# Shared-expert steps moved from ahead of the pair loops to their end

**Trace summary.** The page is one execution under the profiler, slowest core; times in us unless marked ns, Lnnn a source line. Parts: engine busy times, 40 slices in busy tenths (PEclk is TensorE's granted clock), DMA queues, the critical chain, the costliest instruction groups (busy, mean ns, idle before and its releaser), DMA issues.

```text
span 383.9 us, 5964 instructions
## 1 busy us (share of the span) xinstructions
PE 296.3 (77%) x1555; PEld 232.1 (60%) x1559; DVE 248.7 (65%) x809; ACT 170.6 (44%) x511; POOL 110.4 (29%) x123
## 2 busy tenths in 40 slices
PE   2985657879998999992699067789999999999400
PEld 1874445568895777771277045547888887877200
DVE  4899879656563233332984867676777787877357
ACT  2658646643334554440157202125677755554100
POOL 1110310200404424444221000416555106666500
PEclk9996668999999999997599557889999999999855
DMA  8790000495201211123993000103222102222295
GB/s 256 275 406 18 0 0 3 174 435 198 57 1 47 72 47 44 56 70 118 402 410 112 0 0 0 56 2 96 84 83 85 43 1 97 84 83 87 93 353 193
DMA packets 15311, 44.50 MB, mean 116 GB/s; under 512 B 3120, under 2 KB 9520, under 8 KB 14640
## 3 DMA queue, kind: packets, MB, share of 16 engines
q1 hardware_dynamic: 9200, 30.67, 21.1%
q0 software_dynamic: 4608, 12.59, 10.3%
q10 hardware_dynamic: 1472, 0.87, 0.9%
HBM read 34.68 MB, written 9.44 MB: 115 GB/s over the span
## 4 chain that ended last, share of the span: by engine, by line
PE 61%; DVE 25%; DMA 5%; issue 3%; ACT 2%; POOL 2%; DVEq 0%; SPq 0%; ACTq 0%; POOLq 0%
PE bank L1147 47%; PE bank L1144 11%; DVE xr L1042 4%; PE bank L1367 3%; DMA space<-results 3%; DVE amq L700 2%; DMA space<-in_ctxt 2%; POOL results L446 2%; DVE stats L675 1%; DMA results<-space,result_i 1%; DVE space L744 1%; DVE space L751 1%; DVE space L793 1%; DVE space L984 1%; DVE topi L839 1%
## 5 line engine op out<-in xcount | busy, mean ns | idle before, releaser
L1147 PE MATMUL bank<-space 128*128 (+4 forms) x650 | 156.0, 379 | 1.7 <-DVE space L774 1.0
L1147 PEld LDWEIGHTS bank<-space 128*128 128x128 f32 (+1 forms) x650 | 107.5, 181 | 25.8 <-issue 3.3
L439 POOL DMA_INDIRECT space<-ln_rows,token_i x48 | 45.8, 955 | 116.8 <-DVE token_i L903 63.4
L1144 PE MATMUL bank<-cst,space 128*128 128x128 f32 (+1 forms) x285 | 56.0, 286 | 21.4 <-DVE space L991 9.4
L1013 DVE SCALAR_TENSOR_TENSOR space<-space,keep,bank 128x256 f32 x86 | 41.3, 480 | 41.0 <-PE bank L1147 35.0
L446 POOL DMA_INDIRECT results<-space,result_i x48 | 46.8, 976 | 52.2 <-DVE space L1013 49.8
L1144 PEld LDWEIGHTS bank<-cst,space 128*128 128x128 f32 (+1 forms) x285 | 37.6, 145 | 38.0 <-DVE space L991 14.0
L578 ACT ACTIVATE space<-space 128x128 f32<-128x128 f32 x63 | 19.5, 309 | 39.4 <-DVE space L1028 39.4
L1147 PE MATMUL bank<-space,lnT 128*128 128x256 f32 (+1 forms) x128 | 35.9, 410 | 0.0
L596 ACT COPY space<-space 128x256 f32 x86 | 35.4, 412 | 0.1
L1028 DVE TENSOR_SCALAR space<-bank 128x256 f32<-128x256 f32 x63 | 26.7, 424 | 13.5 <-PE bank L1147 10.6
(11 more groups left out here) (182 smaller groups left out, 357.4 us busy)
## 6 DMA issues: line engine op xcount, KB each, us to landing
space<-in_w SPq DMA_DIRECT2D x1, 6528.0 KB, 19.4
space<-in_w SPq DMA_DIRECT2D x1, 6144.0 KB, 19.6
space<-results SPq DMA_DIRECT2D x8, 512.0 KB, 7.5
space<-in_gu SPq DMA_DIRECT2D x1, 3520.0 KB, 11.3
ln_rows<-ln SPq DMA_DIRECT2D x8, 256.0 KB, 11.0
space<-results SPq DMA_DIRECT2D x8, 256.0 KB, 4.9
space<-in_dn0a SPq DMA_DIRECT2D x1, 1408.0 KB, 15.7
xr<-in_x SPq DMA_DIRECT2D x4, 256.0 KB, 6.0
```

Of the source, the lines that this page charges most:

```text
L439: nc.gpsimd.indirect_dma_start(xg[:, j % RING, :], None, ln_rows[f], bass.IndirectOffsetOnAxis(ap=token_i[:, j:j + 1], axis=0)).then_inc(i ...
L1144: return nc.tensor.transpose(dst, src, idn)
L1147: return nc.tensor.matmul(dst, lhsT, rhs, start=start, stop=stop)
```

**Old kernel.**

| what | value |
|---|---|
| time, median of 3 runs | 387.68 us (386.70 to 388.43) |
| the profiled execution: its time / its span | 385.69 us / 383.9 us |
| PE / DVE / ACT / POOL busy | 296.3 / 248.7 / 170.6 / 110.4 us |
| chain of waits, share of the span | PE 61%, DVE 25%, DMA 5% |
| starts of one pair to the next near the end of the loops, layer 0 / layer 1 | 2.27 / 1.41 us |
| granted PE clock, 183 to 208 / 208 to 230 / 230 to 243 / 262 to 308 us | 0.83 / 0.58 / 0.78 / 1.00 |
| load of the second piece of layer 1's weights, from issue to landing | 19.4 us |

**Task.**

```python
# layer 0: 8 experts of width 176, 2 per token, and a shared expert of width 352
masked = top-2 of softmax(xf @ router_w.T), normalised
def step(acc, p):
    wg_e, wu_e, wd_e, g_e = p
    y = _silu(xf @ wg_e) * (xf @ wu_e) @ wd_e
    return (acc + y * g_e[:, None], None)
shared = _silu(xf @ sg) * (xf @ su) @ sd
return (routed + shared)
...
# layer 1: 32 experts of width 128, 4 per token, and a shared expert of width 128
def _clamped_swiglu(x, wg, wu, wd):
    g = jnp.clip(x @ wg.T, -ALPHA, ALPHA)
    u = jnp.clip(x @ wu.T, -ALPHA, ALPHA)
    return jax.nn.silu(g) * u @ wd.T
topv, idx = top-4 of sqrt(softplus(logits)) + expert_bias, normalised
out = out + _clamped_swiglu(flat, shared_gate_w, shared_up_w, shared_down_w)
...
x = x + jnp.tanh(g_ffn[0]) * ffn0(layernorm(x));  x = x + jnp.tanh(g_ffn[1]) * ffn1(layernorm(x))
```

**Modification.** The last part of the shared expert (96 columns in layer 0; all 128 columns in layer 1) is no longer computed ahead of the pair loop. Both pair loops run eight steps longer. A step past the last pair reads its tile of the turned input (`lnT`) in place of a gathered one, multiplies without the row mask `own`, and adds its product with the gate straight to `xr`. In layer 0 sixteen shared steps stay ahead of the loop, and `keep_probs` (the weights of the chosen experts) runs after them. In layer 1 none stay: the pieces of the table building follow each other without steps between them. The second load of layer 1's weights waits for eight more steps, and the clearing of the sum banks in layer 1 is gone.

```diff
@@ sync
-            sp.wait_ge(t_y_psum[0], F0.pairs)
+            sp.wait_ge(t_y_psum[0], F0.pairs + NT)
             sp.dma_start(w1_sb[:, 0:LATE * W1], w1[:, 0:LATE * W1]).then_inc(in_w1, 16)
@@ scalar
-                for i in range(F.pairs + 4):
+                for i in range(steps + 4):
...
+                    if F.pairs <= s < steps:
+                        act.wait_ge(t_y_psum[f], s - 1)
+                        act.wait_ge(t_hT_psum[f], s + 1)
+                        nc.scalar.copy(hT[0:F.last, s % 2, 0, :], bank[4 + s % 2][0:F.last, 0:P]).then_inc(t_hT[f], 1)
...
-            shared_expert(F0)
+            shared_front(F0)
             pairs(F0)
...
-            shared_expert(F1)
             pairs(F1)
@@ vector
+                    if F.pairs <= s < steps:
+                        t = s - F.pairs
+                        dve.wait_ge(t_y_psum[f], s + 1)
+                        nc.vector.scalar_tensor_tensor(xr[:, t, :], bank[6 + s % 2][:, 0:D], gate[:, g:g + 1], xr[:, t, :],
+                                                       ALU.mult, ALU.add).then_inc(t_y[f], 1)
...
+                        if s < F.pairs:
+                            nc.vector.scalar_tensor_tensor(hid[:, s % 2, 0:hidden], sil[:, s % 2, 0:hidden], own[:, s:s + 1],
+                                                           up, ALU.mult, ALU.mult).then_inc(t_h[f], 1)
+                        else:
+                            nc.vector.tensor_tensor(hid[:, s % 2, 0:hidden], sil[:, s % 2, 0:hidden], up,
+                                                    ALU.mult).then_inc(t_h[f], 1)
...
@@ vector, add_results
                             dve.wait_ge(in_yk[f][t], 16)
+                            dve.wait_ge(t_y[f], F.pairs + t + 1)
@@ vector, order of the stages
-                if i == 17:
-                    keep_probs(F0, 2)
-                if i == 18:
-                    nc.vector.memset(hid[:, :, F0.hidden:], 0.0).then_inc(hid_padded, 1)
-
-            shared_expert(F0, 2, beside0)
-            pairs(F0)
+
+            shared_front(F0, 2, beside0)
+            nc.vector.memset(hid[:, :, F0.hidden:], 0.0).then_inc(hid_padded, 1)
+            keep_probs(F0, 2)
+            pairs(F0, 2)
...
-            def beside1(i):
-                if i < 4:
-                    at_places(F1, 2 * i)
-                    at_places(F1, 2 * i + 1)
-                if i == 4:
-                    count_pairs(F1)
-                    keep_rows(F1)
-                if i == 5:
-                    begin_pairs(F1)
-                if i == 6:
-                    keep_pairs(F1)
-
-            shared_expert(F1, 3, beside1)
+            for g in range(F1.packed // GROUP):
+                at_places(F1, g)
+            count_pairs(F1)
+            keep_rows(F1)
+            begin_pairs(F1)
+            keep_pairs(F1)
             keep_probs(F1, 3)
-            pairs(F1)
+            pairs(F1, 3)
@@ tensor, pairs
-                pe.wait_ge(x_done, X_DONE(f, 1) - NT // 2)
                 if f:
                     keep_busy(WARM_TILES)
+                else:
+                    pe.wait_ge(x_done, X_DONE(f, 1) - NT // 2)
...
+                    if F.pairs <= s < steps:
+                        at = P * (s - F.pairs)
+                        pe.wait_ge(t_clip[f] if f else t_h[f], s - 1)
+                        for c in range(DC):
+                            ins = mm(bank[2 + s % 2][:, 0:2 * F.last], lnT[:, c, at:at + P],
+                                     last_up[:, 2 * F.last * c:2 * F.last * (c + 1)], c == 0, c == DC - 1)
+                        ins.then_inc(t_gu[f], 1)
...
+                    if F.pairs <= s < steps:
+                        pe.wait_ge(t_y[f], s - 1)
+                        pe.wait_ge(t_hT[f], s + 1)
+                        mm(bank[6 + s % 2][:, 0:D], hT[0:F.last, s % 2, 0, :], last_down[0:F.last, :]).then_inc(t_y_psum[f], 1)
@@ tensor, order of the stages
             turned(3, lambda b: router(F1, b))
-            clear_sums()
 
             pe.wait_ge(softplus_ready, 1)
             count_choices(F1)
             place_choices(F1)
+            for g in range(F1.packed // GROUP):
+                rows_of(F1, g)
+            end_pairs(F1)
+            spread_pairs(F1)
             pe.wait_ge(in_w1, 16 * 2)
             last1 = w1_sb[:, F1.n * W1:]
...
-            shared_expert(F1, last1, lambda e: 0, lambda e: last1[:, F1.up_cols:], beside1)
-            pairs(F1, up1, down1)
+            pairs(F1, up1, down1, last1, last1[:, F1.up_cols:])
```

More of the change, by code:

```diff
@@ L43, in __init__, with front_steps, width @@
         self.h_chunks = -(-hidden // P)
-    def shared_steps(self):
-        return [(e, t) for e in range(len(self.parts)) for t in range(NT)]
+        self.last = parts[-1]
+    def front_steps(self):
+        return [(e, t) for e in range(len(self.parts) - 1) for t in range(NT)]
+    def width(self, s):
+        return self.hidden if s < self.pairs else self.last
     def part_at(self, e):
@@ L408, in _ @@
             for t in range(NT):
-                sp.wait_ge(x_done, X_DONE(1, 1) + t + 1)
+                sp.wait_ge(x_done, X_DONE(1, 0) + t + 1)
                 sp.dma_start(by_tile[:, t, :], xr[:, t, :]).then_inc(out_done, 16)
@@ L538, in normalise_and_turn, with shared_front @@
                                        bank[b - 1][:].rearrange("p (c s) -> p c s", c=DC)).then_inc(lnT_ready, 1)
-            def shared_expert(F):
-                f, steps = F.f, F.shared_steps()
+            def shared_front(F):
+                f, steps = F.f, F.front_steps()
                 for i in range(len(steps) + 1):
@@ L545, in shared_expert @@
                         hidden = F.parts[steps[i][0]]
[L546 to L551, removed]
+                        act.wait_ge(gu_ready[f], i + 1)
                         after(act, h_done[f], i - 1)
-                        nc.scalar.activation(sil[:, i % 2, 0:hidden], src, ACT.Silu).then_inc(silu_done[f], 1)
+                        nc.scalar.activation(sil[:, i % 2, 0:hidden], bank[4 + i % 2][:, 0:hidden], ACT.Silu).then_inc(silu_done[f], 1)
                     if i >= 1:
@@ L563, in pairs @@
             def pairs(F):
-                f, hidden = F.f, F.hidden
+                f, steps = F.f, F.pairs + NT
                 act.wait_ge(pairs_known, f + 1)
                 tiles = load_tiles(mybir.EngineType.Activation, F, 0)
-                for i in range(F.pairs + 4):
+                for i in range(steps + 4):
                     s = i - 3
-                    if 0 <= s < F.pairs:
+                    if 0 <= s < steps:
+                        hidden = F.width(s)
                         after(act, t_h[f], s - 1)
@@ L966, in keep_probs, with shared_front @@
                 link(nc.vector.tensor_scalar(pr, pr, gate[:, g:g + 1], None, ALU.mult))
-            def shared_expert(F, g, beside):
-                f, steps = F.f, F.shared_steps()
+            def shared_front(F, g, beside):
+                f, steps = F.f, F.front_steps()
                 def add_bank(n):
@@ L978, in add_bank @@
                                                        xr[:, t, :], ALU.mult, ALU.add).then_inc(x_done, 1)
[L980 to L994, removed]
+                for i in range(len(steps)):
+                    hidden = F.parts[steps[i][0]]
+                    dve.wait_ge(silu_done[f], i + 1)
+                    nc.vector.tensor_tensor(hid[:, i % 2, 0:hidden], sil[:, i % 2, 0:hidden],
+                                            bank[4 + i % 2][:, hidden:2 * hidden], ALU.mult).then_inc(h_done[f], 1)
+                    beside(i)
                     last = i - (len(steps) - NT)
@@ L999, in shared_expert, with pairs @@
                     add_bank(n)
-            def pairs(F):
-                f, hidden = F.f, F.hidden
+            def pairs(F, g):
+                f, steps = F.f, F.pairs + NT
                 dve.wait_ge(pairs_known, f + 1)
@@ L1005, in pairs @@
                 tiles = load_tiles(mybir.EngineType.DVE, F, 0)
-                for i in range(2, F.pairs + 6):
+                for i in range(2, steps + 6):
                     s = i - 6
@@ L1022, in pairs @@
                         up = clip[:, s % 2, hidden:] if f else bank[2 + s % 2][:, hidden:2 * hidden]
-                        nc.vector.scalar_tensor_tensor(hid[:, s % 2, 0:hidden], sil[:, s % 2, 0:hidden], own[:, s:s + 1], up,
-                                                       ALU.mult, ALU.mult).then_inc(t_h[f], 1)
+                        if s < F.pairs:
[4 more added lines that the diff above has]
+                                                    ALU.mult).then_inc(t_h[f], 1)
                     s = i - 2
-                    if f and s < F.pairs:
+                    if f and s < steps:
                         dve.wait_ge(t_gu[f], s + 1)
-                        nc.vector.tensor_scalar(clip[:, s % 2, :], bank[2 + s % 2][:, 0:2 * hidden], ALPHA, -ALPHA,
```

(29 more changed lines are left out.)

**Forecast.** It took dependent VectorE-TensorE steps before the loops, TensorE's pace inside, and VectorE's waits for scatters and reload after as bounds. Layer 0 gains 5.5 us, layer 1 gains 7: 387.68 less 12.5 is 375.2 us, range 371.0 to 380.0.

**Outcome.** Faster: a run takes 2.7% less time than it did.

| | before | after |
|---|---|---|
| time, median | 387.19 us (386.05 to 388.43, 4 runs) | 376.16 us (375.87 to 377.46, 4 runs) |
| ratio, 95% interval | | 0.9732 (0.9696 to 0.9767) |
| profiled execution: time / span | 385.69 / 383.9 us | 375.87 / 374.0 us |

A forecast was written before the change was run, and what follows sets the result against it.

The forecast's parts named there:

- in both layers VectorE and TensorE alternate ahead of the loop: Ahead of both pair loops: the two engines alternate through dependent steps, a stretch the change empties; no separate size.
- the split between the layers: Whole kernel: net gain of 5.5 us from layer 0 and 7 us from layer 1.
- layer 0's loop would run 8 to 9 us earlier: Ahead of layer 0's loop: without eight steps of about 1.2 us, VectorE starts near 111 instead of 119.05.
- The prediction's own pieces: VectorE before layer 0's loop, after 106.18: tables 1.5, two banks of sums 1.8, exposed probabilities 1.8 us.
- its way to the other side: Layer 1's first dozen pairs at TensorE's lower clock, 2.8 not 1.6 us: 14 us more, 389.5; slower outcome 0.03.
- layer 0's probabilities: VectorE between layer 0's shared steps and loop: now exposed, counted at 1.8 us.
- 3.5 us come back behind layer 0's loop: Behind layer 0's loop: eight steps end near 185.5, against a first result added at 182.00 before.
- layer 1's first clip would come 10 us earlier: Ahead of layer 1's loop: VectorE could clip at 248.5; slow TensorE puts it near 250.5, against 260.48 before.
- Its terms for VectorE: Layer 1 after 229.18: tables 1.2, eight placements of 0.65, counts 2.6, beginnings 3.7, pair tables 1.8, probabilities 4.1 us.
- 3 us come back at its end: Layer 1's end: steps end at 371.8 against first add 367.28; 32 adds lose 1.5 us of waits.
- the later start of the weight load costs nothing: Second load of layer 1's weights, issued later: still lands far ahead of its use, no cost.

**Why the prediction was right, and where its sum was off.**

The main cause of the outcome: ahead of a pair loop every shared step lengthens the path; behind the loop VectorE would wait for the last scatters and the reload of the results, and there the same steps are mostly covered. For layer 1 this was measured with layer 0's part moved in the same way each time: with layer 1's eight steps in front of the loop the kernel took 384.41 us, and with those steps left out 374.63, so in front they cost 9.8 us (with the order of the table building that they bring); behind the loop they cost 2.2 us by the traces. The stretch that covers them is the wait of 6.79 us for the first reloaded tile and 1.2 us of waits for later ones. In layer 0 the steps behind the loop cost 3.9 us of some 9.6.

- Predicted: 375.2 us in a range of 371.0 to 380.0. Measured: 376.16 us, ratio 0.9732. The direction and the range held, and in the main the mechanism. One part of it did not: the prediction said that in both layers VectorE and TensorE alternate ahead of the loop. That holds ahead of layer 1's, where VectorE was busy 22.85 of 31.3 us before and 14.88 of 21.2 after; ahead of layer 0's TensorE alone set the pace, busy for 6.00 of 6.00 us, and the steps cost about 1.2 us each of its own time. The kernel gained 11.0 us where 12.5 were forecast, and the split between the layers was wrong: with layer 0's part alone moved it took 384.41 us (2.1 us less than the kernel before on the same chip, forecast 5.5), with layer 1's alone 378.25 us (8.25 less, forecast 7).
- The term that was mis-sized: that layer 0's loop would run 8 to 9 us earlier, of which the sum took 9. The prediction's own pieces (1.5, 1.8 and 1.8 us after 106.18) end at 111.3, which is 7.8 us earlier, and VectorE did reach the loop 7.9 us earlier (111.15 against 119.05). The first pair's products began 7.7 us earlier, but the pairs came only 5.6 us earlier. TensorE had been idle for 2.33 us ahead of it, its granted clock fell from 1.00 to 0.50, and the first two pairs took 2.71 and 1.91 us in place of 1.45 and 1.35. With ten products of zeros in the idle stretch the grant stayed at 1.00, the pairs took 1.45 and 1.35 us again, and the kernel took 373.38 us. The Trainium skill, in "TensorE: Matmul & The Clock Gate", Part 1, says that "the default state is throttled, and activity releases the throttle"; the trace agrees, as the grant was 0.50 from 110 to 116 us and rose again only with the loop's own products.
- The prediction did name this loss, as its way to the other side, but at layer 1, where TensorE is idle for longer. There the ten warming products that the kernel already had took 4.43 us at the lower clock, the grant was 1.00 from 246 us on, and the first pair took 1.12 us, as before; it was not slow, though the prediction expected that. VectorE waited 3.01 us for that pair, so these products lay on the path; no run had fewer of them or none. Ahead of layer 0's loop no such products stood. (The prediction's 14 us on top of 375.2 are 389.2 us, and not 389.5.)
- That layer 0's probabilities, now between the shared steps and the loop, would count with 1.8 us: they did not. Computed earlier, between the shared steps, they left the time at 376.78 us (ratio 0.9737, against 0.9732), because VectorE waits for the first pair anyway, 3.86 us with them in their place and 5.63 us without them.
- That 3.5 us come back behind layer 0's loop: 3.9 us, by the traces (5.6 us earlier in the loop, 1.7 us earlier at the first result) and by the kernel without the 96-column part, whose span is 3.9 us shorter.
- That layer 1's first clip would come 10 us earlier, apart from what layer 0 brings: 10.1 us (12.0 in all, 1.9 of them from layer 0). The prediction let TensorE decide, at 250.5, which less layer 0's 1.9 us is 248.6, against 248.47 measured. (Its terms for VectorE add up to 18.6 us, which from 229.18 give 247.8 and not its 248.5; nothing hung on this.) That 3 us come back at its end: 2.2 us, since the first add stood 8.2 us earlier in place of 12.0, and the 32 adds then took 12.75 us in place of 14.4. Of the 3.8 us between 12.0 and 8.2, 1.3 were lost by the last pair's sum (10.7 us earlier), as in both layers the last pairs no longer run closer together when steps follow them.
- That the later start of the weight load costs nothing: it was issued at 179.92 and took 18.8 or 19.3 us, so it landed by 199.2, and layer 1's first pair runs at 247.30.

**What to carry to other kernels.**

Work that depends on nothing near it belongs where an engine already waits for data: price it in both places, and take from the price behind a loop the wait (here scatter and reload, 6.8 us) that it covers. When work is taken out from between dependent steps, look at what its products did for TensorE's clock: an idle stretch of 2.3 us in front of layer 0's loop cost 2.6 us here, and ten products of zeros, put into it, gave them back. Where steps follow a loop, its last pairs no longer run closer together: 5.6 us of gain in the loop were 3.9 at the last pair's sum in layer 0, and 12.0 were 10.7 in layer 1. An exposed piece of work costs nothing if its engine waits behind it for something else; look for the wait after it before adding it to the sum.

**What the runs showed of the hardware.**

The granted clock fell in the second microsecond of an idle stretch of 2.33 us, after a stretch in which TensorE had been nearly always busy (6.00 of 6.00 us from 100 to 106), and was back at 1.00 some 6 us after work had begun again. ScalarE's table for the shared expert's function, which the kernel before loaded at 213.60, ahead of its first shared step, is now loaded inside layer 1's loop (rows of the kernel after):

```profile
247.81 1.28 ACT L580 ACT_TABLE_LOAD   x1
248.26 0.38 PE L1142 MATMUL bank<-cst,space 128*128 128x128 f32 x2
248.47 0.42 DVE L1034 TENSOR_SCALAR space<-bank 128x256 f32<-128x256 f32 x1 [3.01 <-PE bank L1145]
...
249.10 0.31 ACT L580 ACTIVATE space<-space 128x128 f32<-128x128 f32 x1
```

It took 1.28 us and cost about 0.2: the clip that the function reads ended at 248.89, and the function started at 249.10. The Trainium skill, in "ScalarE: Activation LUTs", What ACT_TABLE_LOAD costs, gives about 1283 ns for the load itself, and this row agrees.
